# The last image pair leaves through VectorE and plain stores, and the stores of a filter chunk go one behind the other

**Profile.** How to read it: one execution, slowest core, us unless ns; L and a number is a source line. 1 busy time by engine, 2 the same in 40 slices (tenths; PEclk the granted TensorE clock), 3 DMA queues, 4 the chain that set the end, 5 groups by cost and what they waited for, 6 DMA issues and landing times.

```text
span 1779.9 us, 76274 instructions
## 1 busy us (share of the span) xinstructions
PE 1671.3 (94%) x32219; PEld 1341.4 (75%) x32219; DVE 1318.0 (74%) x3852; ACT 1220.4 (69%) x2699; POOL 749.5 (42%) x986
## 2 busy tenths in 40 slices
PE   5899999999999989897899999999999999999896
PEld 3566676666676766797788888888888888888574
DVE  2677788888877776688577777777777777775885
ACT  5788887887877755555676767777777777775232
POOL 6554455655555544121323443334453434530013
PEclk8899999999999998998999999999999999999998
DMA  4432333343332322378514333333333343235775
GB/s 120 118 82 77 101 88 83 89 105 97 87 101 79 97 66 57 101 222 261 190 37 88 79 69 74 65 82 86 64 83 75 59 90 83 64 87 131 176 147 73
DMA packets 278596, 175.12 MB, mean 98 GB/s; under 512 B 92140, under 2 KB 271778, under 8 KB 276660
## 3 DMA queue, kind: packets, MB, share of 16 engines
q1 hardware_dynamic: 262210, 149.42, 30.5%
q0 software_dynamic: 13664, 20.43, 8.1%
q10 hardware_dynamic: 2384, 0.40, 0.1%
HBM read 99.63 MB, written 83.46 MB: 103 GB/s over the span
## 4 chain that ended last, share of the span: by engine, by line
PE 70%; DVE 12%; issue 5%; POOL 5%; ACT 4%; DMA 3%; SPq 2%; DVEq 0%; POOLq 0%; ACTq 0%
PE banks L1402 21%; PE banks L1380 11%; PE banks L1383 10%; PE banks L409 6%; DVE zone L611 4%; PE banks L403 3%; PE banks L368 2%; PE banks L1694 2%; PE banks L358 2%; PE banks L1681 2%; PE banks L416 2%; PE banks L382 2%; DVE st L598 1%; PE banks L456 1%; DVE W L653 1%
## 5 line engine op out<-in xcount | busy, mean ns | idle before, releaser
L1442 DVE COPY Gm<-banks 128x448 f32<-128x448 f32 x896 | 549.0, 637 | 187.7 <-PE banks L1380 111.1
L1421 ACT ACTIVATE Gm<-banks 128x448 f32<-128x448 f32 x896 | 516.3, 625 | 216.8 <-PE banks L1380 157.1
L1402 PE MATMUL banks<-Gm,U 128*32 128x128 f32 x12544 | 515.1, 274 | 9.9 <-POOL U L1497 6.2
L1402 PEld LDWEIGHTS banks<-Gm,U 128*32 128x32 f32 x12544 | 337.9, 110 | 53.6 <-issue 48.3
L1383 PE MATMUL banks<-V,zone 118*32 118x224 bf16 x7040 | 293.2, 259 | 3.5 <-issue 3.5
L873 POOL TENSOR_TENSOR W<-W,mx 128x280 f32<-128x280 f32 x196 | 130.2, 664 | 227.2 <-DVE mx L660 226.8
L1514 POOL DMA_DIRECT2D Yd<-Zd x106 | 81.8, 772 | 331.2 <-DMA Yd<-Zd 284.9
L1380 PE MATMUL banks<-V,zone 118*128 118x224 bf16 x1824 | 216.2, 261 | 1.5 <-issue 0.9
L1383 PEld LDWEIGHTS banks<-V,zone 118*32 118x32 bf16 x7040 | 193.3, 96 | 5.5 <-issue 5.3
L1380 PEld LDWEIGHTS banks<-V,zone 118*128 118x128 bf16 x1824 | 155.9, 98 | 49.9 <-issue 40.7
L523 ACT ACTIVATE W<-W,mx 128x140 f32<-128x140 f32 x392 | 156.2, 402 | 0.3
(11 more groups left out here) (189 smaller groups left out, 2620.6 us busy)
## 6 DMA issues: line engine op xcount, KB each, us to landing
W<-Vd SPq DMA_DIRECT2D x392, 49.0 KB
Yd<-YS SPq DMA_DIRECT2D x28, 448.0 KB, 4.6
Zd<-YS SPq DMA_DIRECT2D x56, 224.0 KB, 5.2
UL<-Ud SPq DMA_DIRECT2D x27, 448.0 KB, 4.5
Yd<-Zd POOLq DMA_DIRECT2D x95, 112.0 KB, 3.3
YL<-Yd SPq DMA_DIRECT2D x40, 196.0 KB
zone<-Mbf SPq DMA_DIRECT2D x28, 256.0 KB
Vd<-W SPq DMA_DIRECT2D x56, 112.0 KB
```

What stands on the lines that cost most here:

```text
L1402: ins = e.matmul(p[32 * x:32 * x + 32, :], self.U7[(2 * P + ch) % 3][:, sl, 8 * (3 - q):8 * (3 - q) + 32], self.Gm[:, par, r:r + 2, :], st ...
L1421: e.activation(dst, src, ACT.Copy).then_inc(S["gm_act"], 1)
L1442: v.tensor_copy(dst, src).then_inc(S["gm_dve"], 1)
```

**Timings so far.**

| | us |
|---|---|
| median of 3 runs | 1790.41 (1789.75 to 1790.43) |
| the profiled execution | 1782.08, span 1779.9, granted clock 0.978 |
| PE, DVE, ACT, POOL busy in the span | 1671.3, 1318.0, 1220.4, 749.5 |
| share of the chain that ended last | PE 70%, DVE 12%, POOL 5%, ACT 4%, DMA 3% |
| stores of chunks 25, 26 and 27 begin | 1585.84, 1613.16, 1633.16 |
| store Yd<-YS, 448 KB, issue to landing, median | 4.6 |
| GpSimd's additions behind chunk 27 are issued | 1661.14, 1666.84 |
| DVE waits for the loads of pair 3 (zone<-Yd) until | 1678.20 |
| DVE operation L1830 on 98x512, for the last tile, begins and takes | 1762.81, 0.75 |
| POOL issues the two accumulating DMAs of pair 6 | 1765.91, 2.52 for both |

**Task.**

```python
U_plus = jnp.fft.irfft(Vf[None, :, :, None] * Uf_p[:, :, None, :], n=n, axis=1)[:, :sl]
U_minus = jnp.fft.irfft(Vf[None, :, :, None] * Uf_m[:, :, None, :], n=n, axis=1)[:, :sl]
...
out = jnp.einsum('btkd,k,kde->bte', U_plus, s, Mpp)
out = out + jnp.einsum('btkd,k,kde->bte', U_minus, s, Mpm)
...
si = _stu(xi, sigma, phi, M_u[i], M_phi_plus[i], M_phi_minus[i])   # for four lengths, T // 1, 2, 4, 8
...
t = t + _L1_ffn_ref(_ln_t(t), L1_ffn_sigma, L1_ffn_phi, L1_ffn_M_u, L1_ffn_M_phi_plus, L1_ffn_M_phi_minus, L1_ffn_log_weights, L1_ffn_gumbel)
```

**Modification.** In the filter stage SyncE waits, ahead of each of the two Zd stores of a chunk, until the store in front has landed; chunk 27 alone is left as it was. For the last pair (n = 7) SyncE loads the residual rows of `out` into a new buffer RX, behind the loads of pair 3. VectorE multiplies the kept sum and the turned difference by the weight and adds them to RX, in eight operations of 98x256 in place of ScalarE's eight, and SyncE sends RX with six plain stores in place of GpSimd's six accumulating ones. The waits for the last transfers stand at SyncE. Some semaphores of the front stage are merged (`kvsum` into `kvmm`, `d_big` into `d_rpb`), with the same order of waits.

```diff
@@ filter stage, SyncE, store
                 e.dma_start(to, self.YS[0:128:2]).then_inc(S["d_y"], 16)
                 for k in range(2):
+                    if c < NCH - 1:
+                        e.wait_ge(S["d_y"], stored(c) + 16 + 16 * k)
                     e.dma_start(up[:, :, 64 - 64 * k:128 - 64 * k], self.YS[1:128:2, :, 64 * k:64 * k + 64]
                                 ).then_inc(S["d_y"], 16)
@@ inverse stage
+        self.RX = sb("RX", [G, 2, 4, 256])
@@ ScalarE
         for t in range(1, 19):
...
-            if t >= 3:
+            if 3 <= t < 17:
                 self.turned(e, t - 3)
-            if t <= 16:
+            if t <= 14:
                 self.kept(e, t - 1)
@@ VectorE
+    def last_kept(self, v, t):
+        w, q, rx = self.D["wsel"], t % 2, self.RX
+        v.wait_ge(self.S["tsum"], t + 1)
+        if q == 0:
+            v.wait_ge(self.S["d_last"], 32)
+        for k in range(2):
+            at = 8 + 4 * k + q
+            v.scalar_tensor_tensor(rx[:, k, q], self.NT[q][:, k, :], w[0:G, at:at + 1], rx[:, k, q], ALU.mult, ALU.add
+                                   ).then_inc(self.S["last"], 1)
+
+    def last_turned(self, v, t):
+        w, q, rx, p = self.D["wsel"], t % 2, self.RX, self.bank("turn", t)
+        v.wait_ge(self.S["tmm"], t + 1)
+        for x, k in ((0, 1), (1, 0)):
+            at = 8 + 4 * k + 3 - q
+            v.scalar_tensor_tensor(rx[:, k, 3 - q], p[:, 256 * x:256 * x + 256], w[0:G, at:at + 1], rx[:, k, 3 - q],
+                                   ALU.mult, ALU.add).then_inc(self.S["last"], 1)
+
     def vector(self, v):
...
+            if t == 15:
+                self.last_kept(v, 14)
+        self.last_turned(v, 14)
+        self.last_kept(v, 15)
+        self.last_turned(v, 15)
@@ GpSimd
-            self.add_rows(q, n, slice(0, 4))
-        for name, count, rows in (("turned", 30, slice(0, 4, 3)), ("kept", 32, slice(1, 2)), ("turned", 32, slice(2, 3))):
-            q.wait_ge(S["kept"], 30)
-            q.wait_ge(S[name], count)
-            self.add_rows(q, 7, rows)
...
+            self.add_rows(q, n)
@@ SyncE
             load_half(e, D, S, n, 1)
+            if n == 3:
+                e.wait_ge(S["d_t2c"], 112)
+                for k in range(2):
+                    e.dma_start(self.RX[:, k], out_rows(self.out, 7, k)).then_inc(S["d_last"], 16)
+        for count, rows in ((4, slice(0, 4, 3)), (6, slice(1, 2)), (8, slice(2, 3))):
+            e.wait_ge(S["last"], count)
+            for k in range(2):
+                e.dma_start(out_rows(self.out, 7, k)[:, rows], self.RX[:, k, rows]).then_inc(S["d_last"], 16)
```

More of the change, by code:

```diff
@@ L427, in tensor @@
                 e.wait_ge(S["kv2"], n + 1)
-                e.matmul(p[:, 0:128], self.ones, self.kv[:, 2, :], start=True, stop=True).then_inc(S["kvsum"], 1)
+                e.matmul(p[:, 0:128], self.ones, self.kv[:, 2, :], start=True, stop=True).then_inc(S["kvmm"], 1)
             elif k == "a_apply":
@@ L690, in vector @@
                 p = self.filled(k, n)
-                v.wait_ge(S["kvmm"], n + 1)
+                v.wait_ge(S["kvmm"], 2 * n + 1)
                 kv, rb = self.kv, self.rowb
@@ L706, in vector @@
                 v.wait_ge(ch.sem, ch.n)
-                v.wait_ge(S["kvsum"], n + 1)
+                v.wait_ge(S["kvmm"], 2 * n + 2)
                 v.tensor_tensor(kv[:, 3, :], kv[:, 3, :], p[:, 0:128], ALU.add).then_inc(S["kvs"], 1)
@@ L894, in gpsimd @@
                 if n:
-                    q.wait_ge(S["kvmm"], n)
+                    q.wait_ge(S["kvmm"], 2 * n - 1)
                 q.tensor_scalar(self.kv[:, 1, :], self.ones, self.cs[n % 2][:, 128:129], None, ALU.mult).then_inc(S["kv1"], 1)
@@ L952, in setup @@
         e.dma_start(planes.rearrange("h w r c -> (h w) (r c)"), self.biasN.rearrange("p j k -> p (j k)")[0:32, 0:182]
-                    ).then_inc(S["d_big"], 16)
+                    ).then_inc(S["d_rpb"], 16)
         self.load_x(e, 0, 1, 2).then_inc(S["d_xb"], 16)
-        e.wait_ge(S["d_big"], 16)
+        e.wait_ge(S["d_rpb"], 16)
         e.wait_ge(S["cleared"], 5)
@@ L964, in setup @@
         self.clear_columns(e, 0, zero, S["d_zero"])
-        e.wait_ge(S["d_rpb"], 16 * NH)
+        e.wait_ge(S["d_rpb"], 16 + 16 * NH)
         for h in range(NH):
@@ L1083 @@
     tq xnq xtq qmm q kmm k vmm v proj x1 addp xnm addf tm xtm fc1 hid fc2 x2 xnc cov tc
-    csum kv1 kvmm kvb kv2 kvsum kvs kvw xta app addkv t2 xnu rstd0 rstd1 rstd2 rstd3 var0 var1 var2 var3
+    csum kv1 kvmm kvb kv2 kvs kvw xta app addkv t2 xnu rstd0 rstd1 rstd2 rstd3 var0 var1 var2 var3
     pick_dve pick_act mixed mturn cast rest vmul vf vcut
-    d_rp d_xa d_xb d_x0 d_x1 d_x2 d_x3 d_first d_bv d_big d_rpb d_zero d_bias d_rest d_vs0 d_vs1 d_vc0 d_vc1 d_vc2 d_vc3
+    d_rp d_xa d_xb d_x0 d_x1 d_x2 d_x3 d_first d_bv d_rpb d_zero d_bias d_rest d_vs0 d_vs1 d_vc0 d_vc1 d_vc2 d_vc3
     d_t2 d_t2a d_t2b d_t2c d_un0 d_un1 d_pick d_phi d_ml0 d_ml1 d_ml2 d_ml3 d_mo0 d_mo1 d_mo2 d_vd0 d_vd1 d_vb d_ar
@@ L1869, in gpsimd, with add_rows @@
             q.wait_ge(S["turned"], 4 * n + 4)
-            self.add_rows(q, n, slice(0, 4))
-        for name, count, rows in (("turned", 30, slice(0, 4, 3)), ("kept", 32, slice(1, 2)), ("turned", 32, slice(2, 3))):
-            q.wait_ge(S["kept"], 30)
-            q.wait_ge(S[name], count)
-            self.add_rows(q, 7, rows)
[L1875 to L1879, removed]
+            self.add_rows(q, n)
+    def add_rows(self, q, n):
         for k in range(2):
-            q.dma_start(out_rows(self.out, n, k)[:, rows], self.RN[n % 3][:, k, rows], accum_op=ALU.add).then_inc(self.S[f"d_o{n % 3}"], 16)
+            q.dma_start(out_rows(self.out, n, k), self.RN[n % 3][:, k], accum_op=ALU.add).then_inc(self.S[f"d_o{n % 3}"], 16)
     def sync(self, e):
@@ L1894, in sync @@
             load_half(e, D, S, n, 1)
-INVERSE_SIGNALS = "idft half gh bf fixed rows tdif tsum tmm turned kept d_o0 d_o1 d_o2".split()
+            if n == 3:
[6 more added lines that the diff above has]
+                e.dma_start(out_rows(self.out, 7, k)[:, rows], self.RX[:, k, rows]).then_inc(S["d_last"], 16)
+        e.wait_ge(S["d_o0"], 32 * 3)
+        e.wait_ge(S["d_o1"], 32 * 2)
+        e.wait_ge(S["d_last"], 32 + 96)
+        e.wait_ge(S["d_o2"], 32 * 2)
+INVERSE_SIGNALS = "idft half gh bf fixed rows tdif tsum tmm turned kept d_o0 d_o1 d_o2 d_last last".split()
 def program(nc, x, ln1_w, ln1_b, w_qkv, b_qkv, rpb, w_proj, b_proj, ln2_w, ln2_b, w_fc1, b_fc1, w_fc2, b_fc2,
```

**Estimate beforehand.** TensorE was taken to bound the filter stage, with no slack at the hand-over and the tail. The tail's -3 us and the hand-over's +1.5 us summed to -1.5 us: 1788.9 us, 8 in 10 within 1785.8 to 1792.2.

**After the run.** Change in run time: -0.48%.

The changed kernel took 1782.55 us, the kernel before 1790.08 beside it: a ratio of 0.9952, interval 0.9937 to 0.9967, about 8.6 us faster by the ratio (the medians lie 7.5 us apart). A second thing to know ahead: executions of the kernel before spread from 1779.3 to 1795.8 us, and its profiled one, with 1782.08, lay at the quick end. So the two spans, 1779.9 before and 1780.3 after, must not be subtracted; what can be compared is the length of each stage.

A forecast was written before the change was run, and what follows sets the result against it.

The forecast's parts named there:

- None of TensorE's waits in the filter stage is for a store, so there is slack: Filter stage: TensorE bounds the kernel and waits for no store, so VectorE, ScalarE and the store queue have slack.
- hand-over: From the last store of sums at 1633.16 to GpSimd's last additions at 1678, before the inverse stage: +1.5 us (0 to 4).
- The first steps: Hand-over: chunk 25's stores land near 1597.5, additions end near 1627.5, late loads start 2 us later, queue free near 1633.4.
- That crowding: Hand-over: the last store's 1.8 us of slack takes most of the delay, and crowding returns some; no separate size.
- tail: Kernel end, last pair: six plain stores in place of accumulating transfers, end near 1777 rather than 1779.9, -3 us.
- how long pair 6 holds the engines: Tail: pair 6's accumulations fill the DMA engines from 1767 to about 1773.
- 3.4 us for 0.8 MB: Tail: the last pair's plain stores, 0.8 MB, need some 3.4 us of the DMA engines.

The follow-up runs named there:

- the waits alone: Kernel before plus only the waits between a chunk's stores in the filter stage, the last pair as before: ratio 0.9991 (0.9976 to 1.0006).
- the last pair alone: Kernel after without the waits between stores, so only the last pair goes through VectorE and plain stores: ratio 0.9984 (0.9968 to 1.0000).

**Why the prediction was wrong.**

**What the change does to the time.** Its main part is in the filter stage. The stretch from the first store of sums to that of chunk 27 took 723.89, 724.12 and 723.21 us in three traces with the three stores of a chunk sent together, and 718.59, 720.18 and 718.63 with each store waiting for the one in front: -4.6 us on the mean, though TensorE waits there for no store. With the stores together but the loads behind them held back by several us it took 726.18, so it is the spread of the stores that counts. What it takes away is time in which TensorE stands still with no releaser. Such gaps of 0.15 us and more add up to 6.9 to 7.9 us in the stage in the three traces without the waits and to 4.9 to 5.5 in the three with them, 2.4 us of the 4.6. The whole 4.6 us shows when the starts of TensorE's instructions are compared at the boundaries of its blocks of 256: four steps there, summed over the stage, take 23.9 us on the mean without the waits and 19.4 with them, and 11.5 to 11.8 us elsewhere in the blocks in all six.

**What those gaps are.** TensorE stands still because the next block of its instructions comes late. All 64 gaps without a releaser in the six traces stand at one place of a block of 256 instructions, and each ends 2.2 to 2.9 us behind the start of a fetch of 16 KB that had begun 1.7 to 4.4 us into the block instead of the usual 0.8 to 0.9; a block lasts 4.4 us here. Late fetches go with crowded DMA engines: 188 GB/s of other transfers ahead of those over 2 us late, 34 GB/s ahead of the early ones, and with the stores spread 48 are that late instead of 78. With filter matmuls made whole, so that TensorE ran a quarter fewer instructions in a longer time (36.9 in a us instead of 57.5), no such gap was left, the stores being together as before. The Trainium skill, "Runtime: NRT & Kernel Launch", section Instruction fetch mechanics, says that each engine fetches its instructions by its own DMA queue in 16 KiB blocks of 256, and that the cost of a boundary is mostly hidden. This trace agrees with the block (163 packets for 41634 instructions); what is not hidden is 12.5 us (24.2 less 11.7), 1.7% of the stage before. Which transfer delays a fetch is shown in part. Of the 43 gaps with the stores together 28 had a store of sums in flight ahead of the late fetch, of the 21 with the waits 11. The others had none: in the kernel before the gap at 955.15 us stood behind a load of 448 KB, and at 1353.36 us a fetch was late beside 20 GB/s.

**"None of TensorE's waits in the filter stage is for a store, so there is slack": the step that failed.** The rows of waits bore out the first half. But slack in the waits is not slack in the transfers: with the stores of a chunk together, TensorE's own instructions come late more often. The rows with "issue" as releaser (45.3 and 38.7 us of weight loads in the stage, and gaps of matmuls up to 1.59 us) got no term in the sum. The term was put at 0 and measured -4.6 us.

**The hand-over was put at +1.5 us and measured +2.0.** From the store of chunk 27 to VectorE's first operation on pair 3 it took 45.04, 45.13 and 44.56 us without the waits, 46.78, 48.28 and 45.61 with them. The first steps came in kind as forecast. In the first trace with the waits the additions behind chunk 25 landed 2.5 us later (1626.19 against 1623.70; the forecast was 5), the late loads began right behind them, and the queue was free 0.1 us before the store of chunk 27, which still began within 0.2 us of its sums. (The prediction had the additions before land at 1622.3, 1.4 us too early.) But the store went out on the heels of the late loads, and from its start to the first load behind it 7.5, 8.4 and 5.9 us went by instead of 5.7 to 5.8. That crowding, which the prediction called "some" beside the used-up slack, is 1.5 of the 2.0 us on the mean.

**The tail was put at -3 us and gave -0.75 in the span and -0.7 outside it.** Ahead of the last tile sum VectorE's two added operations cost 0.6 us, as foreseen (0.7). Behind it the time to the end of the span fell from 13.1 to 11.75 us on the mean. The forecast had the end 9.3 us behind the last tile sum (1777 against 1767.7). The mis-sized term is how long pair 6 holds the engines. Its accumulating transfers were to be through near 1773, but the second landed at 1775.04 before, and beside the plain stores at 1778.59: 11.1 us from its issue instead of 8.4. The six plain stores meanwhile took 6.79 us to issue, not 3.6, one of them 2.84 us, and their last packet ended at 1779.88. The rate behind "3.4 us for 0.8 MB" (236 GB/s), which no row of the prediction gives, was reached: 259 GB/s from 1775 to 1777, but both pairs shared it, and from 1778 on the engines moved only 29 GB/s. The 0.7 us outside the span (2.0 us of device time less span with the accumulating transfers last, 1.3 with plain stores) had no term, and its cause is open.

**The sum.** -4.6, +2.0, +0.6, -1.3 and -0.7 make -4.1 us (with the unrounded stage means). Measured in twelve executions against seventeen the whole change gave 0.9976 (0.9962 to 0.9989), -4.3 us; the first measurement, 0.9952 (0.9937 to 0.9967), has room for some 6 us at its near end. The excess over 4 us in the first one is not explained: single executions of one kernel lie up to 16 us apart, and in the two traces of the kernel before most of the difference stood ahead of 909 us, in code that the change leaves as it was but for the merged semaphores. The first store of sums came at 909.3 to 913.6 us in three traces with them merged and at 909.3 to 913.9 us in four without, so they show no effect of their own. The changed kernel's 1782.55 us lie below the forecast range of 1785.8 to 1792.2 us. By the second ratio it would be 1786.1 us, just inside; the missing -4.6 us is missing by either. With the waits alone (0.9991, 0.9976 to 1.0006) and the last pair alone (0.9984, 0.9968 to 1.0000) neither was clear of no change; the two together were.

**What to carry to other kernels.**

Idle time with no releaser on a busy engine is not a constant: where the stream of instructions is dense, lay its gaps beside the packets of the instruction queue, and look whether each ends behind a late one and stands at the same place of a block of 256 instructions. If so, spread bursts of transfers that have slack, by letting each wait for the one in front. Ahead of a change of stage the delay comes back (2 of 4.6 us here), and not through the last burst alone: chunk 27 was an exception already, and the delay came through chunks 25 and 26. To leave these two as they were is the next thing to try; no run shows what it gives. Where executions of one kernel scatter more than the effect, compare stages between traces and not spans: here a stage of 724 us repeated within 1 us (1.6 us with the waits) while the spans of one kernel lay 5 us apart.

**What the runs showed of the hardware.**

Instruction fetches share the DMA engines with the data: in this kernel TensorE took up a new block of 256 instructions never sooner than 2.2 us behind the start of its fetch, and stood still where that start was late. The column of time outside the span goes with what is issued last: 2.0 us (1.86 to 2.21 in 29 executions) with accumulating transfers of GpSimd, 1.3 us (1.26 to 1.38 in 12) with plain stores of SyncE; kind, engine and the place of the last waits changed together. And a queue can be held up at the issue itself: the third of the six stores of SyncE, of 98 KB, took 2.84 us to issue with the DMA engines full, where the first, of 196 KB, took 0.33:

```profile
L1921 SPq DMA_DIRECT2D out_dram<-RX x6: 327/478/2837, 1769.2 to 1775.6; - x6
```
